# Softplus on GpSimd and a joint projection of B, C and dt in a row-scanned Mamba-like layer

### What does this kernel compute?

```python
def reference(x, W_in, W_conv, b_conv, dt_bias, A_log, D, gamma, beta, W_out):
    zxbcdt = group_norm(x, groups=32) @ W_in              # 384 -> 768 + 768 + 16 + 16 + 12
    z, xBC, dt = split(zxbcdt)
    dt = softplus(dt + dt_bias)
    xBC = silu(conv2d_depthwise_3x3(xBC, W_conv) + b_conv)
    x_inner, B, C = split(xBC)                            # 12 heads of 64, 16 states
    y = ssd(x_inner * dt, -exp(A_log) * dt, B, C, chunk=64) + x_inner * D
    y = layer_norm(y) * gamma + beta
    return x + (y * silu(z)) @ W_out
```

### What does the change do?

B, C and dt are projected with the weights as the stationary operand, in the split form of the other projections (76 output channels: B at 0, C at 32, dt at 64); ScalarE copies dt out of the bank and four transposes bring it to tokens. The softplus series moves from VectorE to GpSimd, in fifteen operations of 48 elements on each partition; VectorE keeps the reciprocal. The order of all engines' loops and of the stores is new. Ahead of the rows the statistics of x begin with the first block, the weights are loaded behind it and split by ScalarE and GpSimd, the last block comes in four parts, and the first row is scaled by VectorE. Row 0 starts its accumulators by a tap in place of prefilled ones, and row 63 leaves out the taps for a row that doesn't exist.

Cut to its core: the loop order is shown for GpSimd, and in part for TensorE.

```diff
-B0, C0 = 0, 32
+B0, C0, DT0 = 0, 32, 64
 BCP = C0 + NS
-WIN = 2 * DI
-NBC = 2 * NS + NH
+BCW = DT0 + NH
+WIN = 2 * DI + BCW
...
+SERIES = [1.0, 0.08333334437546328, 0.01249965261078056, 0.0022356716210435285, 0.00041856915365596684, 0.00011860135904822913]
...
-            for k in range(2):
-                sp.dma_start(wst[k], W_in[128 * k:128 * k + 128, :]).then_inc(s_wst[k], 16)
-            sp.dma_start(wost, W_out.rearrange("(m p) n -> p m n", p=128)).then_inc(s_wout, 16)
...
+                parts = TAIL if n == NBLOCK - 1 else 1
+                rows = BROWS // parts
+                for i in range(parts):
+                    at = BROWS * blk + rows * i
+                    sp.dma_start(stage[n % 3][:, rows * i * TOK:rows * (i + 1) * TOK],
+                                 xch[128 * k:128 * k + 128, at:at + rows].rearrange("p h n -> p (h n)")).then_inc(
+                                     s_chunk[n % 3] if parts == 1 else s_part[i], 16)
+
+            for n in range(NBLOCK):
                 if n == 2:
-                    sp.wait_ge(s_wsplit, 2)
-                    sp.dma_start(wst[2], W_in[256:384, :]).then_inc(s_wst[2], 16)
-                    sp.wait_ge(s_wosplit, 2)
-                if n == 3:
+                    for k in range(2):
+                        sp.dma_start(wst[k], W_in[128 * k:128 * k + 128, 0:2 * DI]).then_inc(s_wst[k], 16)
+                    sp.dma_start(wtail, W_in[:, 2 * DI:].rearrange("(k p) n -> p k n", p=128)).then_inc(s_wtail, 16)
+                if n == 6:
+                    sp.wait_ge(s_wsplit, 1)
+                    sp.dma_start(wst[2], W_in[256:384, 0:2 * DI]).then_inc(s_wst[2], 16)
...
-                    sp.wait_ge(s_wsplit, 4)
+                if n == 12:
+                    sp.wait_ge(s_wsplit, KC + 3)
                     sp.dma_start(gmat, groups.rearrange("p (k j c) -> p k j c", k=KC, j=KC)).then_inc(s_grp, 16)
                 load_block(n)
+            sp.wait_ge(s_stat, B * (NBLOCK - 2))
+            sp.dma_start(wost, W_out.rearrange("(m p) n -> p m n", p=128)).then_inc(s_wout, 16)
...
             pool.memset(mhalf24, -0.5).then_inc(s_pow, 1)
+            for k in range(KC):
+                pool.wait_ge(s_whi, k + 1)
+                pool.tensor_tensor(win_lo[:, k, 0:2 * DI], wst[k], win_hi[:, k, 0:2 * DI].bitcast(F32), ALU.subtract).then_inc(s_wsplit, 1)
+            for n, (a, b, at) in enumerate(tails):
+                pool.wait_ge(s_whi, KC + n + 1)
+                pool.tensor_tensor(win_lo[:, :, at:at + b - a], wtail[:, :, a:b], win_hi[:, :, at:at + b - a].bitcast(F32),
+                                   ALU.subtract).then_inc(s_wsplit, 1)
             pool.wait_ge(s_pow, 1)
             pool.wait_ge(s_var, 3)
             pool.tensor_tensor(rstd24, var24, mhalf24, ALU.pow).then_inc(s_pow, 1)
+            pool.wait_ge(s_wosplit, 1)
+            pool.tensor_tensor(wout_lo[:, :, :], wost, wout_hi[:, :, :].bitcast(F32), ALU.subtract).then_inc(s_wosplit, 1)
...
             def scale_row(n):
-                if not n.exists():
+                if not n.exists() or n.first():
                     return
...
-                a = dAs[:, r.parity, g, b].rearrange("p s h -> p (s h)").unsqueeze(2).to_broadcast([128, 16, W])
-                pool.tensor_tensor(R[:, :, :, :].rearrange("p s h l -> p (s h) l"), a,
-                                   tri.unsqueeze(1).to_broadcast([128, 16, W]), ALU.mult).then_inc(sem["R"], 1)
+                a = dAs[:, r.parity, b, :, :, 4 * g:4 * g + 4].rearrange("p s a h -> p (s a) h").unsqueeze(3).to_broadcast([128, 4, 4, W])
+                pool.tensor_tensor(R[:, :, :, :].rearrange("p s (a h) l -> p (s a) h l", h=4), a,
+                                   tri.unsqueeze(1).unsqueeze(1).to_broadcast([128, 4, 4, W]), ALU.mult).then_inc(sem["R"], 1)
+
+            def softplus_step(t, n):
+
+                if not t.exists():
+                    return
+                relu, u, rw, q, s, s2, hi_part, mid = (sm[:, n_] for n_ in range(1, 9))
+                low = rw
+                d = dt[:, t.parity].rearrange("p a h -> p (a h)")
+                a = dA[:, t.parity].rearrange("p (b a) h -> p b (a h)", b=2)
+                hi, lo = (dAs[:, t.parity, :, s_].rearrange("p b a h -> p b (a h)") for s_ in range(2))
+
+                def done(ins):
+                    ins.then_inc(sem["dch"], 1)
+
+                if n == 0:
+                    wait(pool, "rcp", t, 1)
+                    done(pool.tensor_tensor(q, u, rw, ALU.mult))
+                elif n == 1:
+                    wait(pool, "dch", t, 1)
+                    done(pool.tensor_tensor(s, q, q, ALU.mult))
+                elif n == 2:
+                    wait(pool, "dch", t, 2)
+                    done(pool.tensor_tensor(s2, s, s, ALU.mult))
+                elif n == 3:
+                    wait(pool, "dch", t, 2)
+                    done(pool.tensor_scalar(hi_part, s, SERIES[5], SERIES[4], ALU.mult, ALU.add))
...
+                elif n == 11:
+                    wait(pool, "dch", t, 11)
+                    wait(pool, "du", t, 4)
+                    wait(pool, "xd", t.back(1), 0)
+                    done(pool.tensor_tensor(d, hi_part, relu, ALU.add))
+                elif n == 12:
+                    wait(pool, "dch", t, 12)
+                    wait(pool, "se_mm", t.back(1), 0)
+                    done(pool.tensor_tensor(dA[:, t.parity], dt[:, t.parity],
+                                            negA[:, :].unsqueeze(1).to_broadcast([128, PR, NH]), ALU.mult))
+                elif n == 13:
+                    wait(pool, "dch", t, 13)
+                    wait(pool, "R", t.back(1), 0)
+                    done(pool.tensor_copy(hi.bitcast(F32R), a))
+                else:
+                    wait(pool, "dch", t, 14)
+                    done(pool.tensor_tensor(lo, a, hi, ALU.subtract))
...
             for j, k, n, t, r, q, o in steps():
+                softplus_step(r, 12)
+                softplus_step(r, 13)
+                masked(q, 1, 0)
+                shift_row(t)
                 decay_state(q, 1)
+                masked(q, 1, 1)
+                softplus_step(r, 14)
+                decay_steps(q, 5)
                 x_dt(q, 2)
-                decay_steps(r, 0)
                 masked(q, 2, 0)
                 masked(q, 2, 1)
-                scale_BC(q, 2, "be")
+                decay_steps(r, 0)
                 decay_state(q, 2)
                 decay_steps(r, 1)
-                decay_state(r, 0)
+                scale_BC(q, 2, "be")
                 for m in range(0, 4):
                     ln_scale(q, m)
-                scale_row(n)
                 decay_steps(r, 2)
+                masked(r, 0, 0)
                 scale_BC(r, 0, "ce")
+                softplus_step(t, 0)
+                decay_state(r, 0)
                 gated(q, 0)
-                masked(r, 0, 0)
+                for m in range(1, 5):
+                    softplus_step(t, m)
                 gated(q, 1)
                 masked(r, 0, 1)
+                gated(q, 2)
+                scale_BC(r, 0, "be")
+                gated(q, 3)
+                x_dt(r, 0)
+                gated(q, 4)
                 scale_BC(r, 1, "ce")
-                gated(q, 2)
-                x_dt(r, 0)
-                gated(q, 3)
-                scale_BC(r, 0, "be")
-                gated(q, 4)
-                scale_BC(r, 2, "ce")
+                softplus_step(t, 5)
+                softplus_step(t, 6)
                 gated(q, 5)
-                decay_steps(r, 3)
+                softplus_step(t, 7)
+                scale_BC(r, 1, "be")
+                softplus_step(t, 8)
                 gated_low(q, 0)
                 gated_low(q, 1)
+                softplus_step(t, 9)
+                scale_row(n)
+                softplus_step(t, 10)
+                decay_steps(r, 3)
+                gated_low(q, 2)
+                gated_low(q, 3)
+                softplus_step(t, 11)
+                x_dt(r, 1)
                 decay_steps(r, 4)
-                masked(r, 1, 0)
-                gated_low(q, 2)
-                masked(r, 1, 1)
-                shift_row(n)
-                gated_low(q, 3)
-                x_dt(r, 1)
-                decay_steps(r, 5)
-                scale_BC(r, 1, "be")
...
+            act.wait_ge(s_init, 4)
+            for k in range(KC):
+                act.wait_ge(s_wst[k], 16)
+                act.activation(win_hi[:, k, 0:2 * DI], wst[k], ACT.Copy).then_inc(s_whi, 1)
+            act.wait_ge(s_wtail, 16)
+            for a, b, at in tails:
+                act.activation(win_hi[:, :, at:at + b - a], wtail[:, :, a:b], ACT.Copy).then_inc(s_whi, 1)
...
+            act.wait_ge(s_wout, 16)
+            act.activation(wout_hi[:, :, :], wost, ACT.Copy).then_inc(s_wosplit, 1)
...
-            def take_bc(t):
+            def take_dt(t):
 
                 if not t.exists():
                     return
-                wait(act, "dtT_mm", t, 1)
```

(187 more changed lines are left out.)

293 lines of the change are left out of this document (113 added, 180 removed), and 18 rows, old and new, of the table FILLS.

### What does the profiler show before the change?

How to read it: one execution, slowest core, us unless ns; L and a number is a source line. 1 busy time by engine, 2 the same in 40 slices (tenths; PEclk the granted TensorE clock), 3 DMA queues, 4 the chain that set the end, 5 groups by cost and what they waited for, 6 DMA issues and landing times.

```text
span 4274.7 us, 116348 instructions
## 1 busy us (share of the span) xinstructions
PE 3972.1 (93%) x44558; PEld 3394.3 (79%) x44558; DVE 3975.5 (93%) x7357; ACT 3319.1 (78%) x5252; POOL 3529.8 (83%) x2566
## 2 busy tenths in 40 slices
PE   0279999999999999999999999999999999999996
PEld 0268888888888888888888888888888888888886
DVE  8789999999999999999999999999999999999992
ACT  0068888888888888888888888888888888888884
POOL 0158898898889889888888988988898898889885
PEclk9989999999999999999999999999999999999998
DMA  9301111111111111111111111111111111111111
GB/s 393 136 20 39 39 39 40 38 39 46 39 38 39 39 39 39 45 40 37 41 39 39 39 44 35 41 42 38 39 39 41 36 41 44 39 39 39 40 29 34
DMA packets 115201, 213.40 MB, mean 50 GB/s; under 512 B 20064, under 2 KB 86496, under 8 KB 111584
## 3 DMA queue, kind: packets, MB, share of 16 engines
q1 hardware_dynamic: 114656, 205.97, 15.4%
HBM read 155.57 MB, written 50.33 MB: 48 GB/s over the span
## 4 chain that ended last, share of the span: by engine, by line
PE 67%; DVE 15%; issue 9%; POOL 4%; ACT 3%; DMA 1%; DVEq 0%; POOLq 0%; SPq 0%; ACTq 0%
PE shared L1118 18%; PE conv L1118 13%; PE shared L1157 10%; PE shared L1198 4%; PE shared L1208 4%; PE shared L1287 4%; PE ybank L1252 3%; PE ybank L1232 3%; PE shared L1265 3%; PE shared L1135 3%; DVE acc L839 2%; DVE yboth L787 2%; POOL S L448 2%; POOL R L405 2%; PE shared L1218 2%
## 5 line engine op out<-in xcount | busy, mean ns | idle before, releaser
L405 POOL TENSOR_TENSOR R<-dAs,cst 128x1024 fp32r<-128x1024 f32 x384 | 731.4, 1905 | 347.8 <-DVE sm L941 280.7
L839 DVE SCALAR_TENSOR_TENSOR acc<-conv,wcv,acc 128x504 f32<-128x504 f32 x1152 | 817.2, 727 | 51.3 <-ACT acc L608 27.2
L843 DVE SCALAR_TENSOR_TENSOR acc<-conv,wcv,acc 128x504 f32<-128x504 f32 x1152 | 817.0, 732 | 6.8
L474 POOL TENSOR_TENSOR yboth<-ya,yboth 128x512 f32<-128x512 f32 x384 | 496.1, 1292 | 79.8 <-ACT ya L547 79.4
L428 POOL TENSOR_TENSOR L<-L,G 128x512 f32<-128x512 f32 x384 | 493.7, 1292 | 3.2 <-ACT L L662 3.1
L967 DVE TENSOR_TENSOR yboth<-ybank,Xboth 64x512 f32<-64x512 f32 (+1 forms) x576 | 396.1, 688 | 103.3 <-PE ybank L1252 91.4
L481 POOL TENSOR_TENSOR ylo<-yboth,yhi 128x768 fp32r<-128x768 f32 x256 | 470.9, 1850 | 8.0 <-ACT yhi L556 8.0
L608 ACT ACTIVATE acc<-conv,bcv,wcv 128x512 f32<-128x512 f32 x384 | 297.2, 774 | 155.9 <-DVE acc L869 155.9
L1118 PE MATMUL conv<-xhi,win_lo 128*128 128x512 f32 x1152 | 369.7, 429 | 32.6 <-DVE acc_bc L843 13.4
L547 ACT ACTIVATE ya<-shared,bet,gam 128x512 f32<-128x512 f32 x384 | 299.2, 779 | 118.9 <-POOL yboth L474 78.3
L439 POOL TENSOR_TENSOR Xboth<-Xboth,dt 128x1024 f32<-128x1024 f32 x192 | 366.2, 1907 | 10.8 <-ACT Xboth L628 5.3
(11 more groups left out here) (131 smaller groups left out, 10634.6 us busy)
## 6 DMA issues: line engine op xcount, KB each, us to landing
xt<-in_x_channels_dram SPq DMA_DIRECT2D x64, 768.0 KB, 4.2
xres<-in_x_dram SPq DMA_DIRECT2D x512, 96.0 KB, 2.4
out_dram<-xres SPq DMA_DIRECT2D x512, 96.0 KB, 2.2
yboth<-in_x_channels_dram SPq DMA_DIRECT2D x8, 2048.0 KB, 9.8
acc<-in_x_channels_dram SPq DMA_DIRECT2D x8, 2048.0 KB, 9.7
Xboth<-in_x_channels_dram SPq DMA_DIRECT2D x8, 2048.0 KB, 9.7
yboth<-in_L_conv_W_in_dram SPq DMA_DIRECT2D x2, 790.0 KB, 9.1
Xboth<-in_W_out_dram SPq DMA_DIRECT2D x1, 1152.0 KB, 8.4
```

Source lines behind the costliest of these rows:

```text
L405: pool.tensor_tensor(R[:, :, :, :].rearrange("p s h l -> p (s h) l"), a, tri.unsqueeze(1).to_broadcast([128, 16, W]), ALU.mult).then_inc(s ...
L474: pool.tensor_tensor(yz[:, m], ya[:, :], yz[:, m], ALU.mult).then_inc(sem["yp"], 1)
L839: return dve.scalar_tensor_tensor(out=a[:, :, 1:W], in0=s3[:, :, 0:W - 1], scalar=weight(ky, 0), in1=a[:, :, 1:W], op0=ALU.mult, op1=ALU.add)
L843: return dve.scalar_tensor_tensor(out=a[:, :, 0:W - 1], in0=s3[:, :, 1:W], scalar=weight(ky, 2), in1=a[:, :, 0:W - 1], op0=ALU.mult, op1=A ...
```

### How fast was the old version?

| What | Value |
|---|---|
| Time before, median of 3 (range) | 4280.56 us (4278.55 to 4281.75) |
| Profiled execution, its span | 4276.6 us, 4274.7 us |
| PE busy, matmuls | 3972.1 us (93%), 44558 |
| DVE busy, instructions | 3975.5 us (93%), 7357 |
| POOL busy, instructions | 3529.8 us (83%), 2566 |
| ACT busy, instructions | 3319.1 us (78%), 5252 |
| Chain that ended last, by engine | PE 67%, DVE 15%, issue 9%, POOL 4%, ACT 3% |
| Transfers in the first 107 us | 393 GB/s |

### Did it help?

Slower: a run takes 0.73% more time than it did.

| | Before | After |
|---|---|---|
| Median of 4 (range) | 4281.16 us (4278.55 to 4284.17) | 4312.20 us (4309.44 to 4313.82) |
| Ratio to before, 95% interval | | 1.0073 (1.0061 to 1.0085) |
| Span of the profiled execution | 4274.7 us | 4312.0 us |

The forecast was 4234 us, between 4180 and 4300. From here on times of parts are of the profiled executions, whose spans differ by 37.3 us.

The account below looks back on a forecast made before the run. The prediction took the start, waiting for the statistics, and TensorE's work in the steady rows (630.28 of 640 us busy) as deciding: 4280 - 26 - 23 = 4231, say 4234 us with more GpSimd waiting, between 4180 and 4300.

Parts of the forecast that it names:

- Net gain about 23 us, if GpSimd keeps up: Steady rows: TensorE loses 180.1 and 39.4 us, gains about 166 and 30 us, for a net gain of about 23 us.
- its whole gain of 46 us: Whole kernel: 26 us at start and end plus 23 in steady rows, less a little more GpSimd waiting.
- GpSimd's load: Steady rows: fifteen operations at 0.28 us add 4.2 us per row, taking GpSimd from 55.1 to 59.3.
- strongest way to slower: Steady rows: GpSimd becomes the limit at 0.4 us per operation; a row lasts 64.1 us, about 4370 us; slower 0.17.
- VectorE's relief is worth little, since it wasn't the limit: Steady rows: taking the series off VectorE, busy for 613.08 of 640 us, gains little; no size given.
- 26 us forecast for start and end: Pipeline fill and drain: statistics end 10 us earlier, first-row scaling saves 3, fewer taps in rows 0 and 63 about 13.

### Why was the prediction wrong?

**The main cause.** The changed kernel is 0.73% slower because a row takes 63.21 us where it took 62.49. TensorE's own work fell by 0.57 us per row; its waits rose from 0.95 to 2.24. In the trace they belong to a loop of one row: 43.6 us of TensorE up to the row's last y, 4.2 us of VectorE, 7.4 us of TensorE, and 8.0 us in which ScalarE's affines (gamma and beta) and GpSimd's gates (the product with silu of z) take turns over one buffer until a bank is free for the fifth transpose of y. No single step of it sets the row: four operations of the series, 1.15 us, stand among the 8.0, and with ten of the fifteen operations left out, these four among them, the changed kernel still took 4305.9 us, a row 63.11 us, since another path through VectorE's taps and GpSimd's masks is about as long.

What is left as the cause, by exclusion, is the new order of the calls together with the projection of B, C and dt by channels that it serves; these two were not separated. It isn't the load of the series on GpSimd as such: the old kernel with the series alone moved, in a good place, took 4233.9 us. Nor is it VectorE's work (with two taps of tile 0, or of tile 5, cut short the changed kernel took 4310.8 or 4312.4 us) or the wait for the residual's load (4310.0 us with the load ahead of a store). Counted from the old kernel with the series moved, whose row is 61.84 us, the rest of the change adds 1.37 us per row.

**"Net gain about 23 us, if GpSimd keeps up": the sum held, the step from it to the row failed.** Nine matmuls per row for the projection and four short transposes in place of the small projection and its transposes were forecast to save 0.36 us per row. The matmuls took 173.8 us over the run and the transposes 26.5, in place of 180.1 and 39.4, which saves 0.30; TensorE's busy time in all fell by 0.57. The prediction took the busy share of TensorE, 630 of 640 us, to mean that a row is as long as its work. That is nearly so where the other engines' work fits behind TensorE's, as in the old kernel with the series in a good place (a row 61.84 us, TensorE's work 61.30). It wasn't so even in the kernel before, where the chain of waits leaves TensorE for 15.0 us of a row, and in the changed one TensorE waits for 2.24 us of each row. The prediction charged nothing for the order, though it saw that every engine's loop had been rewritten. Moved calls alone are worth amounts of the size of its whole gain of 46 us: two other orders of the changed kernel's calls with the same work took 93 and 41 us longer, 4405.3 us (some 18 of the 93 at a lower clock) and 4352.9.

**GpSimd's load: the size was right, the role was wrong.** The forecast was 0.28 us for an operation on 48 elements; the trace shows 0.22 to 0.30, in sum 4.1 us per row. The prediction's strongest way to slower was that GpSimd becomes the limit. Its load alone doesn't make it so: the old kernel with the series in one place keeps GpSimd busy for 609 of 640 us, and TensorE waits for 0.4 us per row. With the same operations spread, seven of them ahead of the low part of y that the output projection needs, that kernel took 4341.9 us. So 108 us hang on the place of fifteen short operations, and the free place was to be seen beforehand: GpSimd idled 4.7 us per row ahead of its last decay step.

**"VectorE's relief is worth little, since it wasn't the limit": wrong.** With the series off VectorE and in the free place, and order and projection as before, a row fell by 0.65 us, and the kernel by 46 us, while TensorE's busy time per row fell by 0.24 alone. VectorE was not the busiest engine, but the chain of the kernel before goes through it in each row, from the reciprocal of the series to the last residual, for which TensorE waited 0.5 us (start, length, what; sm is the series):

```profile
2048.68 0.39 DVE sm L905
...
2055.49 0.95 DVE sm L909
...
2057.78 0.56 DVE xres L950
...
2058.39 1.09 PE shared L1135 x8
```

The operation at L909 lasted 0.98 us on average. In the kernel with the series alone moved that wait is gone.

**The start: 26 us forecast for start and end, 8 measured.** The statistics began at 13.4 us in place of 25.1, yet ended only 3.7 us earlier, not 10: VectorE, which before had waited 0.9 us in all for the blocks, now waited 15.8 us for them, with the weights' transfers among theirs in the queue. The traffic left little to gain: over the first 128 us the DMA engines were busy for 97% of the time both before and after the change, at 393 and 403 GB/s, and it ran until about 141 us before and 138 us after. The first row's scaling on VectorE took 5.45 us, as much as GpSimd's two operations before, and not 3 us less. VectorE's copy of 24 elements ahead of it lasted 5.0 us behind GpSimd's split of W_out. Between the scaled first row and its decays, where row 0's taps are halved, some 10 us were saved, so that the decays came 9.1 us earlier; the end got 1.1 us longer. Start and end were not run apart, so what each edit there is worth is not shown.

**What stays open.** Whether the projection by channels could keep the gain of the old order wasn't settled. By the waits in the program it needs the split of x, and so the last gate projection of two rows earlier, ahead of the taps of B and C, so that the old order of the calls can't simply be kept with it; that combination wasn't run. Five operations of the series stayed in the changed kernel in every run, so what their places cost there isn't known either. The two orders tried by hand were both worse, and a third run showed why single waits mislead: with the exponential alone moved ahead of the first affine, TensorE's largest wait (0.92 us per row) went away, another rose from 0.46 to 1.55, and the kernel took 4313.4 us. A second buffer for the affine's result, which would cut the turns of ScalarE and GpSimd apart, wasn't tried.

### What carries over to other kernels?

A busy share of 98% doesn't make an engine's work the length of a row: it says that the present order of the calls hides most of the rest. An engine that isn't the busiest can still stand in the chain of waits. When a change rewrites the order, look for the loop from one row to the next in the chain of waits, engine by engine, and price that, with the next longest path beside it. Put short added operations where their engine already waits, and behind whatever the busiest engine needs next; and take out a wait only after asking what comes second there.

### What did the runs show of the hardware?

A copy of 24 elements on VectorE lasted 4996 ns in the changed kernel, where it had lasted 178 ns before. It began 0.07 us after a long operation of GpSimd, and both ended together (start, length, engine and line):

```profile
152.27 5.03 POOL L395 TENSOR_TENSOR wout_lo<-yboth,wout_hi 128x2304 fp32r<-128x2304 f32 x1
152.34 5.00 DVE L907 COPY gn_s<-L 128x24 f32<-128x24 f32 x1 [4.36 <-POOL L L393]
```

The Trainium skill, "SBUF — State Buffer", section "Who interferes with whom", says that copies can enter a mode of VectorE that takes a port pair shared with GpSimd, and that whoever starts first holds it for the whole instruction. The trace agrees: 5.00 us beside 5.03.

In the steady rows of the changed kernel one of the six decay steps takes 2.90 us on GpSimd, where the others take 1.91: it begins 0.6 us into VectorE's split of x, which lasts 1.76.

The series on VectorE in the kernel before shows the like. Three of its operations on 48 elements took 0.17 to 0.19 us at the shortest, but 0.83, 1.03 and 1.73 us in the median. In the row that follows 2000 us each of the three ended within 0.1 us of an operation of GpSimd that had begun before it, as here:

```profile
2055.33 1.04 POOL L419 TENSOR_TENSOR CE<-Cbd,DE 128x512 f32<-128x512 f32 x1
2055.41 1.02 DVE L909 TENSOR_TENSOR sm<-sm 128x48 f32<-128x48 f32 x1
```

In the old kernel with the series alone moved VectorE's busy time per row fell by 6.3 us, while GpSimd's rose by 3.6.
